# Degree counting in a graph layer with a mixture of experts: destination ids split 6+6 bits, one-hots of a group made by two bulk comparisons

**Profiler page.** How to read it: one execution, slowest core, us unless ns; L and a number is a source line. 1 busy time by engine, 2 the same in 40 slices (tenths; PEclk the granted TensorE clock), 3 DMA queues, 4 the chain that set the end, 5 groups by cost and what they waited for, 6 DMA issues and landing times. The chain is left out here.

```text
span 1094.3 us, 19286 instructions
## 1 busy us (share of the span) xinstructions
PE 715.3 (65%) x4059; PEld 470.1 (43%) x4060; DVE 712.8 (65%) x2013; ACT 485.9 (44%) x1030; POOL 635.9 (58%) x588
## 2 busy tenths in 40 slices
PE   4833434343543435567666198159999999999995
PEld 3522222121221213233333176137777777777773
DVE  4766858696796969776666467945555555555553
ACT  2424434363443535554544244224554554555552
POOL 6767777676776767777777452224344344334332
PEclk9955555555555555555555589579999999999998
DMA  8867787786867868766666376742222222222210
GB/s 252 291 217 228 229 273 229 283 285 211 299 218 277 283 201 284 265 219 224 213 224 225 135 242 216 259 155 44 38 33 42 42 37 44 44 39 44 38 15 1
DMA packets 80130, 188.68 MB, mean 172 GB/s; under 512 B 14316, under 2 KB 44899, under 8 KB 77759
## 3 DMA queue, kind: packets, MB, share of 16 engines
q1 hardware_dynamic: 45772, 114.00, 28.8%
q0 software_dynamic: 32400, 71.75, 25.7%
q10 hardware_dynamic: 1890, 2.27, 0.7%
HBM read 105.30 MB, written 84.57 MB: 174 GB/s over the span
## 5 line engine op out<-in xcount | busy, mean ns | idle before, releaser
L771 POOL DMA_INDIRECT arena<-h_rows,arena x383 | 410.9, 1073 | 137.4 <-issue 84.0
L1052 DVE SCALAR_TENSOR_TENSOR arena<-arena 128x256 f32<-128x256 f32 x416 | 198.5, 477 | 127.5 <-ACT arena L860 90.0
L860 ACT ACTIVATE arena<-arena 128x256 f32<-128x256 f32 x416 | 189.8, 500 | 119.3 <-DMA arena<-h_rows,arena 108.9
L1434 POOL DMA_INDIRECT xs<-ffn_in,q_tok x56 | 58.3, 1041 | 189.0 <-ACT xs L1517 187.8
L1611 PE MATMUL ps<-arena,xs 128*128 x1344 | 156.1, 273 | 2.2 <-DVE xs L1549 2.2
L1587 PE MATMUL ps<-arena,xs 128*128 x672 | 155.6, 382 | 0.9 <-DVE xs L1530 0.9
L1611 PEld LDWEIGHTS ps<-arena,xs 128*128 128x128 f16 x1344 | 130.0, 98 | 31.9 <-issue 7.3
L1549 DVE SCALAR_TENSOR_TENSOR xs<-ps,sh,xs 128x512 f16<-128x512 f32 x112 | 78.9, 746 | 86.8 <-ACT xs L1510 86.8
L1501 ACT ACTIVATE xs<-xs 128x512 f32<-128x512 f32 x112 | 70.5, 630 | 101.6 <-DVE xs L1540 100.0
L1063 DVE TENSOR_SCALAR arena<-arena 128x128 bf16<-128x128 bf16 x416 | 110.6, 266 | 0.0
L1441 POOL DMA_INDIRECT out_dram<-xs,q_tok x56 | 88.1, 1573 | 32.9 <-ACT xs L1517 17.0
(11 more groups left out here) (253 smaller groups left out, 1059.1 us busy)
## 6 DMA issues: line engine op xcount, KB each, us to landing
running_max<-arena SPq DMA_DIRECT2D x104, 512.0 KB, 3.7
arena<-in_L_ffn_W_dram SPq DMA_DIRECT2D x16, 1024.0 KB, 6.6
w_parts<-arena SPq DMA_DIRECT2D x8, 1024.0 KB, 10.3
arena<-h_rows,arena POOLq DMA_INDIRECT x383, 3.7
arena<-w_parts SPq DMA_DIRECT2D x5, 1024.0 KB, 6.9
arena<-in_L_ffn_b_dram SPq DMA_DIRECT2D x1, 4096.0 KB, 14.9
early_columns<-arena SPq DMA_DIRECT2D x4, 896.0 KB, 4.8
ffn_in<-arena SPq DMA_DIRECT2D x1, 3300.0 KB, 12.1
```

The costliest lines, as they stand in the source:

```text
L771: pool.indirect_dma_start(gath[:, s, :], None, h_dram, bass.IndirectOffsetOnAxis(idxg[:, k, s:s + 1], 0), bounds_check=last_h, oob_is_err= ...
L860: act.activation(run[:, k, s, :], gath[:, s, :], ACT.Copy, scale=col(w_e, g * G + s)).then_inc(s_scaled, 1)
L1052: dve.scalar_tensor_tensor(out=run[:, k, s, :], in0=before, scalar=col(flag, g * G + s), in1=run[:, k, s, :], op0=ALU.add, op1=ALU.max).th ...
```

**Starting point.**

| what | value |
|---|---|
| time, median of 3 runs | 1095.39 us (1093.16 to 1095.93) |
| profiled execution: time, span | 1096.04 us, 1094.3 us |
| mean granted clock of TensorE | 0.711 of full speed |
| TensorE matmul busy | 715.3 us, 65% |
| VectorE busy | 712.8 us, 65%, 2013 instructions |
| ScalarE busy | 485.9 us, 44% |
| GpSimd busy | 635.9 us, 58% |
| gathers of h rows (L771) | 383, 1073 ns each |
| scaling of a column (L860) | 416, 500 ns each |
| fold of a column (L1052) | 416, 477 ns each |
| low one-hot, a column (L1063) | 416, 266 ns each |
| high one-hot, a group (L1062) | 26, 681 ns each |

**Computes.**

```python
def _L0_gnn_ref(feat, weight, src, dst, W_pool, b_pool, W_self, b_self, W_neigh, b_neigh):
    h = jax.nn.relu(feat @ W_pool.T + b_pool)
    m = h[src] * weight
    neigh = jax.ops.segment_max(m, dst, num_segments=n)
    deg = jax.ops.segment_sum(jnp.ones((src.shape[0],), feat.dtype), dst, num_segments=n)
    neigh = jnp.where((deg > 0)[:, None], neigh, jnp.zeros((), feat.dtype))
    return feat @ W_self.T + b_self + (neigh @ W_neigh.T + b_neigh)
...
x = x + _L0_gnn_ref(_layernorm(x, axis=-1), edge_weight1, src, dst, ...)
x = x + _L0_ffn_ref(_layernorm(x, axis=-1)[None], ...)[0]   # 8 experts, the best 2 of each token, hidden 1024
```

**Modification.** The destination is split into 6 low and 6 high bits. Both one-hots of a group are 16 x 64 elements, and each is made by one comparison over all 16 columns at once: the high one at step 3 of a group, the low one at step 5, where before the high one was made at step 0 and the low one column by column over all 16 steps. The product of the one-hots is 64 x 64, and the degrees stay in such a table; node 128 t + p sits at row p of column 2t for p < 64 and at row p - 64 of column 2t + 1 otherwise. The sums at the end take even and odd columns apart, with two matrices more that shift by 64 rows (made by GpSimd at the start), in six products instead of two.

```diff
-        iota_b = carve([P], BF16)
-        oh_lo = carve([G, P], BF16)
-        oh_hi = carve([G, 32], BF16)
+        iota_b = carve([HALF_P], BF16)
+        oh_lo = carve([G, HALF_P], BF16)
+        oh_hi = carve([G, HALF_P], BF16)
...
-        lo_f = carve([COLS])
+        lo_f = carve([COLS], BF16)
+        tri_up = carve([P])
+        ident_up = carve([P])
...
-        INDEX_AT, MAX_AT, HIGH_AT, BASE_AT = 1, 7, 8, 11
+        INDEX_AT, MAX_AT, HIGH_AT, BASE_AT, CELLS_AT = 1, 7, 8, 11, 3
...
-        IOTA_H = iota_b[:, 0:32].unsqueeze(1).to_broadcast([P, G, 32])
+        CELLS = [P, G, HALF_P]
+        IOTA_H = iota_b.unsqueeze(1).to_broadcast(CELLS)
...
-                link(dve.tensor_scalar(part_i[:, :], dst_i[:, :], P - 1, None, ALU.bitwise_and))
+                link(dve.tensor_scalar(part_i[:, :], dst_i[:, :], HALF_P - 1, None, ALU.bitwise_and))
...
-                link(dve.tensor_scalar(part_i[:, :], dst_i[:, :], 7, None, ALU.arith_shift_right))
+                link(dve.tensor_scalar(part_i[:, :], dst_i[:, :], 6, None, ALU.arith_shift_right))
...
-                            if s == 0:
+                            if s == CELLS_AT:
                                 dve.wait_ge(s_cnt, g)
-                                hi = hi_f[:, bass.ds(g * G, G)].unsqueeze(2).to_broadcast([P, G, 32])
+                                hi = hi_f[:, bass.ds(g * G, G)].unsqueeze(2).to_broadcast(CELLS)
                                 dve.tensor_tensor(oh_hi, hi, IOTA_H, ALU.is_equal)
-                            last = dve.tensor_scalar(oh_lo[:, s, :], iota_b[:, :], col(lo_f, g * G + s), None,
-                                                     ALU.is_equal)
-                            if s == G - 1:
-                                last.then_inc(s_oh, 1)
+                            if s == CELLS_AT + 2:
+                                lo = lo_f[:, bass.ds(g * G, G)].unsqueeze(2).to_broadcast(CELLS)
+                                dve.tensor_tensor(oh_lo, lo, IOTA_H, ALU.is_equal).then_inc(s_oh, 1)
...
-                link(dve.tensor_copy(deg[:, :], ps[:, 2, 0:NT]))
+                link(dve.tensor_copy(deg[0:HALF_P, :], ps[0:HALF_P, 2, 0:HALF_P]))
                 dve.engine_nop().then_inc(s_dg, 1)
-                link(dve.tensor_scalar(dmask[:, :], deg[:, :], 0.0, None, ALU.is_gt))
...
-                dve.wait_ge(s_dsum, 1)
+                dve.wait_ge(s_dsum, 3)
+                link(dve.tensor_scalar(dmask[:, :], ps[:, 3, 128:128 + NT], 0.0, None, ALU.is_gt))
...
-                            last = pe.matmul(ps[:, 2, 0:32], oh_lo[:, s, :], oh_hi[:, s, :],
+                            last = pe.matmul(ps[0:HALF_P, 2, 0:HALF_P], oh_lo[:, s, :], oh_hi[:, s, :],
                                              start=False, stop=False)
...
-                pe.matmul(ps[:, 3, 0:NT], tri_le[:, :], deg[:, :], start=True, stop=True)
-                pe.matmul(ps[:, 3, 64:64 + NT], ones[:, :], deg[:, :], start=True, stop=True).then_inc(s_dsum, 1)
+                low, up = deg[0:HALF_P, 0:2 * NT:2], deg[0:HALF_P, 1:2 * NT:2]
+                for at, a, b in ((128, ident[0:HALF_P, :], ident_up[0:HALF_P, :]),
+                                 (64, ones[0:HALF_P, :], ones[0:HALF_P, :]),
+                                 (0, tri_le[0:HALF_P, :], tri_up[0:HALF_P, :])):
+                    pe.matmul(ps[:, 3, at:at + NT], a, low, start=True, stop=False)
+                    pe.matmul(ps[:, 3, at:at + NT], b, up, start=False, stop=True).then_inc(s_dsum, 1)
```

More of the change, by code:

```diff
@@ L33 @@
 P = 128
+HALF_P = 64
 N, D = 3125, 256
@@ L253, in gnn_moe @@
         tmp = sb("tmp", [P, NT + 1])
-        deg = sb("deg", [P, NT])
+        deg = sb("deg", [P, HALF_P])
         dmask = sb("dmask", [P, NT])
@@ L274, in gnn_moe @@
         q_tok = sb("q_tok", [P, MOE_TILES], I32)
-        zrow = sb("zrow", [P, 32])
+        zrow = sb("zrow", [P, HALF_P])
         tab_e = sb("tab_e", [1, MOE_TILES + RING])
@@ L403, in _ @@
                 pool.memset(valid[:, :], 1.0).then_inc(s_memc, 1)
-                pool.wait_ge(s_memc, 5)
+                pool.memset(tri_up[:, :], 1.0).then_inc(s_memc, 1)
+                pool.memset(ident_up[:, :], 0.0).then_inc(s_memc, 1)
+                pool.wait_ge(s_memc, 7)
+                pool.affine_select(out=ident_up[:, :], in_=ident_up[:, :], compare_op=ALU.not_equal, fill=1.0,
+                                   base=HALF_P, pattern=[[-1, P]], channel_multiplier=1).then_inc(s_const, 1)
+                pool.affine_select(out=tri_up[:, :], in_=tri_up[:, :], compare_op=ALU.is_ge, fill=0.0,
+                                   base=-HALF_P, pattern=[[1, P]], channel_multiplier=-1).then_inc(s_const, 1)
                 pool.affine_select(out=tri_lt[:, :], in_=tri_lt[:, :], compare_op=ALU.is_gt, fill=0.0,
@@ L719, in body @@
                             store_w2(it)
-                sp.dma_start(run_dram[P * COLS:P * COLS + 1, :].rearrange("a (p c) -> (a p) c", c=32),
-                             zrow[0:D // 32, :]).then_inc(s_zero, 16)
+                sp.dma_start(run_dram[P * COLS:P * COLS + 1, :].rearrange("a (p c) -> (a p) c", c=HALF_P),
+                             zrow[0:D // HALF_P, :]).then_inc(s_zero, 16)
                 load_weights(0, 0)
@@ L913, in _ @@
                 link(dve.tensor_copy(dst_f[:, :], dst_i[:, :]))
-                link(dve.tensor_copy(iota_b[:, :], iota_r[:, :]))
+                link(dve.tensor_copy(iota_b[:, :], iota_r[:, 0:HALF_P]))
                 dve.wait_ge(s_ld, 16 * 8)
@@ L1267, in _ @@
                 pe.wait_ge(s_cb, 1)
-                pe.matmul(ps[:, 2, 0:32], oh_lo[:, 0, :], oh_hi[:, 0, :], start=True, stop=False)\
+                pe.matmul(ps[0:HALF_P, 2, 0:HALF_P], oh_lo[:, 0, :], oh_hi[:, 0, :], start=True, stop=False)\
                   .then_inc(s_cb, 1)
@@ L1327, in _ @@
                 pe.wait_ge(s_bx, GROUPS)
-                pe.matmul(ps[:, 2, 0:32], ones[:, :], zrow[:, :], start=False, stop=True).then_inc(s_dgr, 1)
+                pe.matmul(ps[0:HALF_P, 2, 0:HALF_P], ones[:, 0:HALF_P], zrow[:, :], start=False, stop=True).then_inc(s_dgr, 1)
                 pe.wait_ge(s_dg, 3)
-                pe.matmul(ps[:, 3, 0:NT], tri_le[:, :], deg[:, :], start=True, stop=True)
-                pe.matmul(ps[:, 3, 64:64 + NT], ones[:, :], deg[:, :], start=True, stop=True).then_inc(s_dsum, 1)
+                low, up = deg[0:HALF_P, 0:2 * NT:2], deg[0:HALF_P, 1:2 * NT:2]
[4 more added lines that the diff above has]
+                    pe.matmul(ps[:, 3, at:at + NT], b, up, start=False, stop=True).then_inc(s_dsum, 1)
                 def turn(n):
```

**Outcome.** Change in run time: +2.1%.

The kernel with the change takes 1117.87 us (median of 4, 1116.41 to 1119.94) against 1095.52 us before: ratio 1.0212, 95% interval 1.0189 to 1.0234. It is 22 us slower, where 31 us less were forecast. The profiled execution has a span of 1118.2 us.

The account below looks back on a forecast made before the run. VectorE was taken to pace seven looped passes at about 46 us; without its stall GpSimd would bound them at 41 us. Saving 4.5 us times seven, 31 us, from 1095.52 us gave 1064 us, range 1053 to 1088.

Parts of the forecast that it names:

- GpSimd's pace: Seven looped passes with weight work, 112 to 434 us: GpSimd then bounds each at 41 us, 30 gathers at 1.07 + 0.30 us.
- The stall at the jump back: VectorE's "issue" idle time in the looped passes, about 8 us a pass, was expected to vanish as 28 of 113 instructions go.
- VectorE's saving: Comparisons per group: 3.3 us removed, two of 1.15 us added; about 1.0 us saved, counted as 0.5 us.
- The later groups and the tail: Later passes are bound by GpSimd and gain nothing; six small products for the degrees lie beside a transfer, below 1 us.
- The six small products for the degrees: Degree sums, six products instead of two: they lie beside a transfer and cost below 1 us.
- The way in which it could end slower: Stall stays and 1.15 us lumps delay ScalarE and index copy 0.5 us in each of 26 groups: 1105 us; slower 0.07.

**Why the prediction was wrong.**

**The main cause.** The kernel became 22 us slower because each bulk comparison reads two tensors in SBUF for 1.2 us and holds up the gathers that GpSimd makes beside it. A gather that starts inside such a comparison took 1.64 us instead of 1.00 us, and each of these 49 ended 0.86 to 0.88 us after the comparison did. In all, 383 gathers took 43 us more, 1186 ns each against 1073. With the second source of the comparisons moved to PSUM (as float32, where it had been bfloat16), gathers took 1085 ns, 38 us less in all, and the kernel 1084.3 us instead of 1117.9; with the comparisons left out, 1084.4 us; with reductions of one source and the same length in their place, 1085.9 us. Of the 38 us, some 31 us lie in the 49 gathers. Most of the rest lies in gathers of 2.33 us at the boundaries of groups, beside other operations that hold gathers up (15 such gathers after the change, 6 with the source in PSUM, none before); how the comparisons bring more gathers there isn't shown.

The Trainium skill, "SBUF — State Buffer", section "SBUF: two separate sides", states that a VectorE operation with two SBUF inputs and a GpSimd operation that reads SBUF contend for one port pair, which is locked for the whole instruction while the other waits. The trace agrees for a gather, which reads its row numbers from SBUF: 1.64 us with both sources in SBUF, 1.00 us with one in PSUM, and an end that follows the end of the comparison.

**The failed step: GpSimd's pace was taken as fixed.** The prediction held that a pass with weight work would come down from 46 to 41 us, GpSimd's 30 gathers at 1.07 + 0.30 us. It was right that GpSimd would bound the pass, and wrong to use the 1.07 us measured beside short comparisons. In the seven passes after the change a gather took 1.23 us, and a pass 45.9 us. So the passes, from which 31 us were to come, gave nothing: they took 4 us more than before. With the source in PSUM a pass took 43.0 us and a gather in it 1.12 us, so 41 us was also a little low: gathers beside dense VectorE work still take up to 2.33 us.

**The stall at the jump back: right, but over-sized.** The prediction expected it to vanish with 28 instructions a pass (they were 30 by its own edit) and to bring 31 us. It vanished: VectorE's 49 us of idle time by issue between 130 and 420 us became none, and a pass records 217 VectorE instructions instead of 277, with register and semaphore instructions counted. The prediction had VectorE set the pace of the passes, but GpSimd had waited for it less than it idled: the wait for the index copy fell from 22.8 to 1.2 us. So 21.6 us of waiting went, and 43 us of longer gathers came. Even with the source in PSUM, where the comparisons hold nothing up, the whole change was worth 11 us (1095.5 to 1084.3 us) and not 31.

The role of the body's length was put to the test with empty instructions. At 273 recorded instructions a pass there was no stall. In a kernel without the comparisons a pass of 323 had it again, 33 packets of instructions fetched against 1, but only 3.3 us a pass, and that kernel took 1071.9 us and not more. The Trainium skill, "Runtime: NRT & Kernel Launch", section "Instruction fetch mechanics", says that a jump stalls when its target isn't among the two blocks of 256 instructions held. The runs agree that a longer body fetches again at each jump. That 273 are without and 277 with a stall fits a dependence on where the blocks begin, which no run here shows by itself.

**VectorE's saving: right and worth nothing by itself.** The comparisons were estimated at 1.15 us and took 1.217 us. VectorE's busy time in a pass fell from 34.73 to 32.46 us. It had nothing to give, since GpSimd bounded the passes.

**The later groups and the tail.** "GpSimd bounds them, so they gain nothing" left out that they could lose, and most of the loss lies there. Groups 16 and 17, straight code behind the passes, took 35.3 us before and 42.2 us after. The last eight groups, without weight work, took 148.8 us before and 158.7 us after, 10 us more; with the source in PSUM they took 146.9 us. The six small products for the degrees cost nothing: from the last fold to the first gather of the maxima 11.0 us in both kernels.

**The way in which it could end slower** was given as a stall that stays and lumps that delay ScalarE, 1105 us (0.5 us in each of 26 groups would be 1108). The stall went, and lumps of the same length and place but of one source gave 1085.9 us, so that was not the mechanism. The right rival, that the kind of operation on one engine sets the length of those on another, was missing. The trace of the kernel before had a hint: the 25 gathers that overlap its 512-element comparison of two sources have a mean of 1.41 us, against 1.07 us for all, and the ten longest, 1.78 to 2.04 us, end 0.87 to 0.97 us after the comparison.

**What stays open.** 28 empty instructions a group, without bringing back a stall, took the changed kernel from 1117.9 to 1101.3 us, with the gathers that start outside a comparison shorter by 4%. Whether that is gaps between VectorE's instructions or a shift in time wasn't settled. Of the 23.9 us between the two profiled spans, 23.1 lie in the span of the gathers of the edge stage; the last us was not traced.

**What to carry to other kernels.**

When GpSimd issues the transfers that pace a loop, look at its duration per transfer beside each kind of VectorE work before merging small operations into bulk ones: here long comparisons with two SBUF sources lengthened it (1.64 us), and one operand in PSUM or a reduction of one source did not (1.00 us). Before removing a stall, add up the waits of the engine that paces the stage, not the idle time of the stalled one; here 49 us of idle time stood for 22 us of waiting. And where a bound is taken from another engine's mean duration, ask whether the change touches that duration.

**What the runs showed of the hardware.**

A tensor-tensor comparison of 1024 elements takes 1.21 to 1.22 us with both sources in SBUF or with one in PSUM as float32, so moving a source costs VectorE nothing, while a gather started beside it takes 1.64 us in one case and 1.00 us in the other. A reduction of one SBUF source, 1.21 us long, leaves gathers at 1.00 us too. In the changed kernel a gather that is held up ends 0.86 to 0.89 us after the comparison or fold that holds it (98 gathers), and one that starts within 0.03 us of a fold's start isn't held up (eight gathers). A normalisation of 256 float32 elements, with one source in SBUF, held gathers up as well (0.85 to 0.87 us behind its end, six gathers). Empty instructions on VectorE made kernels faster: 16.6 us with the bulk comparisons, and 12.5 us (1084.4 to 1071.9 us) without them, where they even brought a stall of 3.3 us a pass with them; the reason is open.
